# Every 52nd chunk's rows of an edge pass fetched by SyncE, row by row from registers, instead of by GpSimd's gather

### Which function is being tuned?

```python
def _sage_conv(x, src, dst, W_l, b_l, W_r):          # called twice
    gathered = jnp.take(x, src, axis=0)
    summed = jax.ops.segment_sum(gathered, dst, num_segments=N_NODES)
    deg = jax.ops.segment_sum(jnp.ones_like(dst, dtype=x.dtype), dst, num_segments=N_NODES)
    mean_nb = summed / jnp.maximum(deg, 1.0)[:, None]
    return mean_nb @ W_l + b_l + x @ W_r
...
def _L1_gnn_ref(feat, norm, weight, w_comp, h_bias, loop_weight, src, dst, etypes):
    w_full = jnp.einsum('rb,bdo->rdo', w_comp, weight)
    x_rel = jnp.einsum('nd,rdo->rno', feat, w_full)
    msg = x_rel[etypes, src] * norm
    agg = jax.ops.segment_sum(msg, dst, num_segments=N)
    return jax.nn.relu(agg + h_bias + feat @ loop_weight)
```

### Which lines change?

In each of the three passes, the chunks 47, 99, ... 411 (8 of 416) are no longer gathered by GpSimd. SyncE copies their indices to DRAM as one list and from there to one partition, loads them 16 at a time into registers, and starts one copy per row, 128 a chunk, into one of two buffers. Each copy is 257 words long, of which 256 are used, and the tables get one row more, so that the last copy stays inside. It starts the third fetched chunk only when the first has been summed. GpSimd gathers the other 408 chunks: 384 in its loop, and 24 in instructions behind it. TensorE takes a fetched chunk from those buffers, with a second small matmul against ones for the count columns of the mean passes. The stores of the sort are started by ScalarE, after its own copy, instead of SyncE.

```diff
@@ -692,16 +692,13 @@
             nc.scalar.copy(m.source[:, at:at + QUAD], both[:, :, 0])
             nc.scalar.copy(m.local[:, at:at + QUAD], both[:, :, 1])
             nc.scalar.copy(self.flat[:, i % 2, :], self.colds[:, :, :].rearrange("p j n -> p (j n)")).then_inc(self.kept, 1)
-
-    def sync(self, sp):
-        m = self.m
-        for i in range(self.count):
-            at = self.chunk(i)
             b, q = at // CB, at % CB
-            sp.wait_ge(self.kept, i + 1)
-            sp.dma_start(m.cold[b * P:(b + 1) * P, q * P:(q + QUAD) * P], self.flat[:, i % 2, :]).then_inc(self.stored[i % 2], 16)
+            a.wait_ge(self.kept, i + 1)
+            a.dma_start(m.cold[b * P:(b + 1) * P, q * P:(q + QUAD) * P], self.flat[:, i % 2, :]).then_inc(self.stored[i % 2], 16)
+
+    def end(self, a):
         for u in range(2):
-            sp.wait_ge(self.stored[u], self.count // 2 * 16)
+            a.wait_ge(self.stored[u], self.count // 2 * 16)
 
 
 
@@ -933,7 +930,51 @@
 
 
 
-def over_edges(nc, m, name, table, column, weighted=False, parity=None, counting=False, root=None, masks=False, into="XN"):
+class FetchedRows:
+
+
+
+    EVERY, AT = 52, 47
+    COUNT = len(range(AT, NC, EVERY))
+    WIDE = D + 1
+    BATCH = 16
+
+    def __init__(self, m, st, table, column):
+        self.m, self.column = m, column
+        self.flat = table.rearrange("n d -> (n d)")
+        self.rows = st.sb("fetched", [P, 2, self.WIDE])
+        self.lines = st.sb("lines", [1, self.COUNT * P], I32)
+        self.listed, self.lines_in = st.sem("listed"), st.sem("lines_in")
+        self.rows_in = [st.sem(f"fetched_in{u}") for u in range(2)]
+
+    def is_fetched(self, c):
+        return c % self.EVERY == self.AT
+
+    def before(self, c):
+
+        return len(range(self.AT, c, self.EVERY))
+
+    def sync(self, sp, summed):
+        m = self.m
+        sp.dma_start(m.listed.rearrange("(n p) -> p n", p=P), m.slot[:, self.AT::self.EVERY, self.column], allow_slow_non_contiguous=True).then_inc(self.listed, 16)
+        sp.wait_ge(self.listed, 16)
+        sp.dma_start(self.lines[:, :], row(m.listed)).then_inc(self.lines_in, 16)
+        sp.wait_ge(self.lines_in, 16)
+        registers = [sp.alloc_register(f"{self.rows.name}_row{j}") for j in range(self.BATCH)]
+        for n in range(self.COUNT):
+            if n >= 2:
+                sp.wait_ge(summed, self.AT + (n - 2) * self.EVERY + 1)
+            for first in range(0, P, self.BATCH):
+                sp.load(registers, self.lines[0:1, n * P + first:n * P + first + self.BATCH])
+                for j in range(self.BATCH):
+                    source = sp.snap(registers[j], min_val=0, max_val=self.flat.shape[0] // D - 2)
+                    sp.dma_start(self.rows[first + j:first + j + 1, n % 2, :], row(self.flat[bass.ds(source * D, self.WIDE)])).then_inc(self.rows_in[n % 2], 16)
+
+    def wait(self, pe, n):
+        pe.wait_ge(self.rows_in[n % 2], (n // 2 + 1) * P * 16)
+
+
+def over_edges(nc, m, name, table, whole, column, weighted=False, parity=None, counting=False, root=None, masks=False, into="XN"):
 
 
 
@@ -952,6 +993,10 @@
         sort = ChunkSort(nc, m, st, parity) if parity is not None else None
         masks = EdgeMasks(nc, m, st) if masks else None
         product = RootProduct(nc, m, st, root[0], root[1], into)
+        fetch = FetchedRows(m, st, whole, column)
+        gathered = [c for c in range(NC) if not fetch.is_fetched(c)]
+        batches = [gathered[first:first + HALF] for first in range(0, len(gathered), HALF)]
+        place = {c: g for g, c in enumerate(gathered)}
         block = st.block()
 
         @block.scalar
@@ -962,24 +1007,31 @@
                 product.scalar(a, c)
                 if masks:
                     masks.scalar(a, c)
+            if sort:
+                sort.end(a)
 
         @block.sync
         def _(sp):
             product.load(sp)
-            if sort:
-                sort.sync(sp)
+            fetch.sync(sp, summed)
 
         @block.gpsimd
         def _(gp):
+            def gather(r):
+                gp.indirect_dma_start(out=got[:, r, 0:D], out_offset=None, in_=table,
+                                      in_offset=bass.IndirectOffsetOnAxis(ap=index[:, r:r + 1], axis=0)).then_inc(rows_in[r], 16)
+
             gp.wait_ge(ones_in, 1)
-            with gp.Fori(0, NC // RING) as i:
+            with gp.Fori(0, len(gathered) // RING) as i:
                 for h in range(2):
                     gp.wait_ge(index_in, i * 2 + h + 1)
                     gp.sem_inc(turn)
                     for r in range(h * HALF, (h + 1) * HALF):
-                        gp.indirect_dma_start(out=got[:, r, 0:D], out_offset=None, in_=table,
-                                              in_offset=bass.IndirectOffsetOnAxis(ap=index[:, r:r + 1], axis=0)
-                                              ).then_inc(rows_in[r], 16)
+                        gather(r)
+            for b in range(len(gathered) // RING * 2, len(batches)):
+                gp.wait_ge(index_in, b + 1)
+                for j in range(len(batches[b])):
+                    gather(b % 2 * HALF + j)
 
         @block.vector
         def _(v):
@@ -997,7 +1049,13 @@
                 ins.then_inc(hot_in, 1)
 
             def indices(b):
-                v.tensor_copy(index[:, b % 2 * HALF:(b % 2 + 1) * HALF], m.slot[:, b * HALF:(b + 1) * HALF, column]).then_inc(index_in, 1)
+                first, last = batches[b][0], batches[b][-1] + 1
+                hole = [c for c in range(first, last) if fetch.is_fetched(c)]
+                for start, end in ((first, hole[0]), (hole[0] + 1, last)) if hole else ((first, last),):
+                    if start < end:
+                        at = b % 2 * HALF + place[start] - b * HALF
+                        ins = v.tensor_copy(index[:, at:at + end - start], m.slot[:, start:end, column])
+                ins.then_inc(index_in, 1)
 
             v.memset(got[:, :, D:TW], 1.0).then_inc(ones_in, 1)
             indices(0)
@@ -1025,8 +1083,8 @@
                     v.wait_ge(product.kept, c // product.STEPS + 1)
                 v.tensor_tensor(acc, acc, agg[:, c % BANKS, 0:width], ALU.add).then_inc(added, 1)
                 product.vector(v, c, added)
-                if c % HALF == HALF - 1 and c + HALF + 1 < NC:
-                    indices(c // HALF + 2)
+                if c in place and place[c] % HALF == HALF - 1 and place[c] // HALF + 2 < len(batches):
+                    indices(place[c] // HALF + 2)
                 if sort:
                     sort.vector(v, c)
                 if masks:
@@ -1036,10 +1094,19 @@
         def _(pe):
             for c in range(NC):
                 pe.wait_ge(hot_in, c + 1)
-                pe.wait_ge(rows_in[c % RING], (c // RING + 1) * 16)
+                if fetch.is_fetched(c):
+                    fetch.wait(pe, fetch.before(c))
+                else:
+                    pe.wait_ge(rows_in[place[c] % RING], (place[c] // RING + 1) * 16)
                 if c >= BANKS:
                     pe.wait_ge(added, c - BANKS + 1)
-                nc.tensor.matmul(agg[:, c % BANKS, 0:width], hot[:, c % RING, :], got[:, c % RING, 0:width], start=True, stop=True).then_inc(summed, 1)
+                if fetch.is_fetched(c):
+                    ins = nc.tensor.matmul(agg[:, c % BANKS, 0:D], hot[:, c % RING, :], fetch.rows[:, fetch.before(c) % 2, 0:D], start=True, stop=True)
+                    if width > D:
+                        ins = nc.tensor.matmul(agg[:, c % BANKS, D:width], hot[:, c % RING, :], m.ones[:, 0:width - D], start=True, stop=True)
+                    ins.then_inc(summed, 1)
+                else:
+                    nc.tensor.matmul(agg[:, c % BANKS, 0:width], hot[:, c % RING, :], got[:, place[c] % RING, 0:width], start=True, stop=True).then_inc(summed, 1)
                 if sort:
                     sort.tensor(pe, c, lambda k: hot[:, k % RING, :])
                 product.tensor(pe, c)
@@ -3225,7 +3292,9 @@
 
     with ExitStack() as ctx:
         m = Memory(nc, ctx)
-        rows = m.rows = nc.dram_tensor("rows_table", (NP, D), F32).ap()
+        rows_whole = nc.dram_tensor("rows_table", (NP + 1, D), F32).ap()
+        rows = m.rows = rows_whole[0:NP, :]
+        m.listed = nc.dram_tensor("listed", (FetchedRows.COUNT * P,), I32).ap()
         m.made = nc.dram_tensor("made_rows", (2 * NP + (2 * N // P + 8) * P, D), F32).ap()
         wide = nc.dram_tensor("wide_table", (NP, TW), F32).ap()
         m.aside = nc.dram_tensor("aside", (NP, D), F32).ap()
@@ -3237,13 +3306,14 @@
             m.toward = m.buffer(held, "toward", [EP, 2, BY_PRODUCT])
             setup(nc, m, a["x"], a["src"], a["dst"], a["edge_type_16"], a["edge_weight1"])
             place_edges(nc, m, "place", m.made, rows, a["L0_gnn_W1_l"])
-        over_edges(nc, m, "sage0_edges", rows, 0, parity=0, counting=True, root=(a["L0_gnn_W1_r"], a["L0_gnn_b1"]))
```

(10 more changed lines are left out.)

### What does the profiler show before the change?

How to read it: one execution, slowest core, us unless ns; L and a number is a source line. 1 busy time by engine, 2 the same in 40 slices (tenths; PEclk the granted TensorE clock), 3 DMA queues, 4 the chain that set the end, 5 groups by cost and what they waited for, 6 DMA issues and landing times. The chain is left out here.

```text
span 5501.5 us, 79084 instructions
## 1 busy us (share of the span) xinstructions
PE 4391.8 (80%) x22365; PEld 3162.4 (57%) x22365; DVE 3282.7 (60%) x11021; ACT 1958.8 (36%) x7058; POOL 2969.6 (54%) x3107
## 2 busy tenths in 40 slices
PE   2978887888779898777688598867958896688959
PEld 1646665666469344444355477746847775577736
DVE  8877766766755323655545566663156665566663
ACT  4941111000123111000111366662336666466643
POOL 4777774777635001777421477713447773777620
PEclk9988988999889999877799677778967777677779
DMA  1024443444446333333322444424544442444410
GB/s 39 17 60 117 118 117 103 118 118 117 136 144 197 148 153 151 105 105 105 123 84 84 121 133 133 133 92 148 189 133 133 130 133 78 135 133 133 119 36 24
DMA packets 289186, 632.58 MB, mean 115 GB/s; under 512 B 61822, under 2 KB 154892, under 8 KB 285452
## 3 DMA queue, kind: packets, MB, share of 16 engines
q0 software_dynamic: 140000, 368.06, 23.8%
q1 hardware_dynamic: 144188, 255.04, 13.6%
q10 hardware_dynamic: 4592, 4.59, 0.3%
HBM read 508.27 MB, written 119.19 MB: 114 GB/s over the span
## 5 line engine op out<-in xcount | busy, mean ns | idle before, releaser
L2280 POOL DMA_INDIRECT gat_edges_got<-wide_table,gat_edges_index x1248 | 1196.8, 959 | 534.0 <-issue 508.2
L2505 ACT ACTIVATE gat_edges_got<-gat_edges_got 128x64 f32<-128x64 f32 x4056 | 976.7, 334 | 0.1
L980 POOL DMA_INDIRECT sage_edges_got<-rows_table,sage_edges_index x832 | 797.0, 958 | 316.2 <-issue 249.9
L2551 PE MATMUL gat_edges_agg<-gat_edges_got,XN 128*128 128x260 f32 x2496 | 929.3, 521 | 14.2 <-ACT gat_edges_got L2505 9.5
L2413 DVE TENSOR_TENSOR AGG<-AGG,gat_edges_agg 128x260 f32 x1248 | 521.4, 418 | 422.2 <-PE gat_edges_agg L2551 412.3
L2551 PEld LDWEIGHTS gat_edges_agg<-gat_edges_got,XN 128*128 128x128 f32 x2496 | 599.3, 260 | 145.7 <-ACT gat_edges_got L2505 24.6
L980 POOL DMA_INDIRECT rel_edges_got<-related_table,rel_edges_index x416 | 394.7, 949 | 508.6 <-SPq L82 382.2
L1042 PE MATMUL sage_edges_agg<-sage_edges_got,sage_edges_hot 128*128 128x260 f32 x1664 | 532.9, 435 | 150.4 <-DVE sage_edges_hot L996 84.5
L2529 PEld LDWEIGHTS gat_edges_maxima<-gat_edges_tops,XN 128*128 128x128 f32 x2496 | 453.6, 267 | 94.9 <-DVE gat_edges_tops L2311 73.4
L2529 PE MATMUL gat_edges_maxima<-gat_edges_tops,XN 128*128 128x4 f32 x2496 | 432.1, 301 | 36.8 <-DVE gat_edges_tops L2311 36.5
L1042 PEld LDWEIGHTS sage_edges_agg<-sage_edges_got,sage_edges_hot 128*128 128x128 f32 x1664 | 293.6, 206 | 266.8 <-DVE sage_edges_hot L996 170.6
(11 more groups left out here) (489 smaller groups left out, 7310.4 us busy)
## 6 DMA issues: line engine op xcount, KB each, us to landing
ffn_experts_w1s<-in_L_ffn_W_dram SPq DMA_DIRECT2D x112, 512.0 KB, 3.9
related_table<-rel_outs SPq DMA_DIRECT2D x24, 2048.0 KB, 6.3
gat_edges_cold<-cold_hot SPq DMA_DIRECT2D x78, 512.0 KB, 3.9
gat_edges_got<-wide_table,gat_edges_index POOLq DMA_INDIRECT x1248
ffn_weights_w<-in_L_ffn_w_dram SPq DMA_DIRECT2D x16, 1024.0 KB, 7.8
sage_edges_got<-rows_table,sage_edges_index POOLq DMA_INDIRECT x832, 2.8
cold_hot<-sage_edges_sort_flat SPq DMA_DIRECT2D x104, 128.0 KB
rows_table<-XN SPq DMA_DIRECT2D x15, 640.0 KB, 3.4
```

The lines of the kernel that those rows point to most:

```text
L980: gp.indirect_dma_start(out=got[:, r, 0:D], out_offset=None, in_=table, in_offset=bass.IndirectOffsetOnAxis(ap=index[:, r:r + 1], axis=0)) ...
L2280: gp.indirect_dma_start(out=got[:, k, :], out_offset=None, in_=table, in_offset=bass.IndirectOffsetOnAxis(ap=index[:, k:k + 1], axis=0)).t ...
L2505: ins = nc.scalar.activation(features, features, ACT.Copy, scale=rows_of(b, k)[:, h * HW + HC:(h + 1) * HW])
L2551: nc.tensor.matmul(agg[:, c % BANKS, 0:TW], hot[:, c % RING, :], rows_of(b, k), start=True, stop=True).then_inc(summed, 1)
```

### How fast was the old version?

| | before |
|---|---|
| time, median of 3 | 5511.02 us (5509.8 to 5511.32) |
| profiled execution, span | 5501.5 us |
| instructions in the span | 79084 |
| busy: TensorE / VectorE / ScalarE / GpSimd | 4391.8 / 3282.7 / 1958.8 / 2969.6 us |
| first pass (sage0), gathers begin to end | 361.9 to 886.5 us |
| third pass (rel), gathers begin to end | 2176.5 to 2696.7 us |
| mean granted TensorE clock over the span | 0.832 |

### What did the forecast say?

GpSimd was taken to set the pace of the three edge passes, provided SyncE keeps up. From 5511 us, 30 us for the saved gathers came off and 3 us for added work came on: 5484 us, range 5475 to 5515.

### What happened to the run time?

Change in run time: +0.67%.

| | before | after |
|---|---|---|
| time, median | 5510.41 us (5506.16 to 5511.32) | 5541.73 us (5538.41 to 5553.88) |
| ratio to before, 95% interval | | 1.0067 (1.0054 to 1.008) |
| profiled execution: its own time / its span | not recorded / 5501.5 us | 5543.79 / 5542.1 us |
| pass sage0, sage1, rel | 535.5, 533.0, 526.6 us | 546.0, 547.0, 539.9 us |

By the medians the change made the kernel 31 us slower, a ratio of 1.0057; the ratio in the table is taken over all the runs. The two profiled executions are 40.6 us apart, as the one before (5501.5 us) was faster than the runs timed beside it.

The account below looks back on a forecast made before the run.

Parts of the forecast that it names:

- GpSimd sets the pace, and eight gathers less are worth 10 us a pass: Plain edge passes: GpSimd takes 1.26 us a chunk, so 8 of 416 gathers fewer save 10.1 us a pass.
- A fetch takes 50 us, perhaps 58, and fits into 64.2 us: SyncE's fetch of one chunk: rows 41 us, register loads 8.6 us, perhaps gaps, within the time of 51 gathers.
- The other way that the forecast weighed, to a slower kernel: SyncE's rows cost 0.378 us, 66 us a chunk; passes about 543 instead of 523 us, time 5570 us; slower 0.19.
- TensorE has some 17% to spare, far more than the 2% asked of it: Plain edge passes: TensorE, next after GpSimd, is busy 124.4 of 150 us, so it can follow the faster pace.
- ScalarE's stores, the split matmuls, the unrolled gathers cost about 1 us a pass: Added work in each pass: eight small matmuls, stores on ScalarE's mostly idle queue, last 24 gathers unrolled; charged 1 us.

### Why was the prediction wrong?

The prediction was 5484 us, 26 us faster; the kernel took 5541.73 us and was 31 us slower.

**The main cause.** SyncE brings the rows of a fetched chunk too late, and the whole pass is tied to it. In a pass it starts its first copy after 17.5 us, since the list of indices goes to DRAM and back, and then makes eight fetches of 64.7 us, one after the other. The first chunk's rows are in 82.5 us after the start of the first pass; TensorE had run out of other work 11.3 us before. Every later fetch comes 64.7 us behind the one before it, while GpSimd takes 64.2 us for the 51 gathers between, so the late start is never won back at GpSimd's pace. The last rows come 536 us after the start, and the pass ends behind them at 546.0 us instead of the estimated 525.4 us that GpSimd alone would have allowed. With the first chunk (47) left to GpSimd, and the other seven fetched as before, the kernel took 5477.42 us against 5502.34 us, ratio 0.9954: TensorE had its first fetched rows about 45 us ahead of need, and waited 1.9 us in all for the fetched chunks of the first pass.

**GpSimd sets the pace, and eight gathers less are worth 10 us a pass.** Right, as long as nothing else stops it. With half of each fetched chunk's rows not copied, so that SyncE was in time, the kernel was 24 us faster than before, where 30 us were forecast for the gathers, and its three passes were 28 us shorter; with seven chunks fetched in time it was 25 us faster, of the 26 us that 3 x 7 x 1.26 promises.

**A fetch takes 50 us, perhaps 58, and fits into 64.2 us.** This is the step that failed; the term was mis-sized, and a fetch takes 64.7 us. The instructions cost about what the rows of the kernel before said: 0.225 us for a one-row copy (0.252 forecast), 0.044 and 0.029 us for the register work, 1.23 us for a load of sixteen registers (1.07 forecast). That makes 128 x 0.298 + 8 x 1.23 = 48 us. The gaps between instructions were underestimated: a row took 0.416 us from start to start, so 0.118 us of each is gap, 15 us a chunk, where 8 us had been allowed; some 1.6 us more a chunk are in none of these terms. The other way that the forecast weighed, to a slower kernel, had nearly the right time for a fetch, 66 us, but by luck: its copy was too dear (0.378 us), and it had no gaps. Its 5570 us was too slow, as it took each pass to grow by 20 us; they grew by 10.5 to 14.0 us.

**When the fetches begin.** The sum had no term for the list; only the way to a slower kernel did. It costs 17.5 us before the first copy. Where a fetch is short, that does no harm: with half of the rows a fetch took 33 us, the list was still made, and the gain came. Where a fetch lasts as long as the gathers beside it, it counts in full. With the list made once and used by both mean passes, the second pass shrank from 547.0 to 529.7 us with all eight fetches still there. That is still some 7 us more than 533.0 - 10.1 = 522.9 us, so the list was not the whole loss; the rest goes with the length of the fetch.

**TensorE has some 17% to spare, far more than the 2% asked of it.** That is less slack than it seems in the mean passes. Behind a late chunk TensorE and VectorE between them catch up at what they can really do. From the second fetched chunk on, the work ahead of a fetched chunk is done 4.7 us before its rows come, so by this estimate 52 chunks take 64.7 - 4.7 = 60.0 us, 1.15 us each, against GpSimd's 1.26 us (the busy share alone, 124.4 of 150 us, would make it 1.04 us); in the relational pass it is 16.2 us, so 0.93 us each. Which of the two engines limits this, no run parts. The clock does not account for the loss: the mean granted TensorE clock in the three passes was 0.87, 0.89 and 0.78 of full speed, against 0.89, 0.91 and 0.78 before, and with the last fetched chunk left to GpSimd it was 0.91, 0.90 and 0.81 while the mean passes were still longer than before.

GpSimd runs ahead by 16 chunks at least, 20 us, and a lag of that size stops it. With the last chunk (411) left to GpSimd and the first one still late, the copies ended 54 us before the last gather; still the sums of the first pass lagged 20.6 us behind the gathers' even pace at chunk 67 and 17.7 us at chunk 379 (7.5 and 7.6 us in the kernel before), GpSimd spread its gathers over 523 us instead of 514 us, and the kernel took 5513.92 us against 5500.71 us, ratio 1.0019.

**ScalarE's stores, the split matmuls, the unrolled gathers cost about 1 us a pass.** Nothing here contradicts it. The stores alone moved to ScalarE gave 5500.7 us against 5500.71 us. The matmuls and the unrolled gathers are in both runs that became faster, and these reached 24 of 30 and 25 of 26 us.

**The traffic of the copies.** That single-row copies hold up the gathers is not what made the kernel slower: a gather took 957 ns in the mean passes, 958 before, and seven fetched chunks with the last one left out gave 1.0019, but with the first one left out 0.9954, with the same number of copies. A small cost of theirs stays open: the two gains fell 6 and 1.5 us short of their sums, and their intervals reach some 7 to 9 us to either side.

### What carries over to other kernels?

Work handed to an idle engine must be in time for its first use and not only on average: count its chain from the start of the stage, with the preparation, and compare the arrival of each piece with the moment at which the consumer comes to it. A helper whose period equals that of the engine it relieves never makes up a late start, so leave the first pieces to the old path or prepare ahead. Price a loop of small instructions by start to start and not by the sum of durations, and do not read an engine's idle share as the rate at which it can catch up.

### What did the runs show of the hardware that was not expected?

On SyncE, 28% of the time of a row (0.118 of 0.416 us) was in none of its three instructions. A load of sixteen registers from SBUF took 1.23 us, so 77 ns a register. A load of one register on the same queue, in the expert layers of the kernel before, took 0.26 to 0.57 us:

```profile
L2991 SPq TENSOR_LOAD <-EXPERT x112: 262/460/570, 1569.8 to 3955.9; - x112
```

The Trainium skill, "DMA: Bandwidth & Descriptors", section "Latency and other measured facts", names about 600 ns as the floor of a `tensor_load`. The loads of one register in this trace are all below it, and the measurement is what counts here.
